# Delta block: products with the rows of w taken once with 64 columns instead of twice with 32

## The diff under test

The attention weights no longer have a tensor of their own. They are the third plane of `qk`, right behind the keys, so that for one token tile and head the 32 columns of keys and the 32 columns of weights are reached by one operand of 2x32. `att_w` and `carry` become one function `by_w`: 128 matmuls with 64 columns. `make_qp` and `make_mt` now read alternate groups of 32 columns of the two banks (the view `gram`) instead of the lower and the upper half. The semaphore `aw_made` is gone. `add_in` stays at 32 columns.

```diff
@@ -1513,7 +1513,7 @@
     xp = sb("xp", [P, 2, PAD + S])
     sg, bg = sb("sg", [P, 2, 3 * P]), sb("bg", [P, 2, NT, 9])
     tok = sb("tok", [P, 2, 3, NT, P])
-    qk, part_b, base = sb("qk", [P, 2, 2, NT, P]), sb("part_b", [P, 2 * S]), sb("base", [P, 2 * S])
+    qk, part_b, base = sb("qk", [P, 2, 3, NT, P]), sb("part_b", [P, 2 * S]), sb("base", [P, 2 * S])
     sq = sb("sq", [P, 2 * S])
     va, ra, ta = (sb(f"{n}a", [P, NT]) for n in ("v", "r", "t"))
     vb, rb, tb = (sb(f"{n}b", [P, 36]) for n in ("v", "r", "t"))
@@ -1522,7 +1522,7 @@
     by_v, by_k, rq, rq2, scale = sb("by_v", [P, G]), sb("by_k", [P, G]), sb("rq", [P, 2, G]), sb("rq2", [P, 2, G]), sb(
         "scale", [P, 3, NT])
     kq, qp = sb("kq", [P, 2, NCH, 2, 32]), sb("qp", [P, NCH, 32])
-    a_mask, A, TT, att = sb("a_mask", [P, G, 32]), sb("A", [P, G, 32]), sb("TT", [P, G, 32]), sb("att", [P, 2, G, 32])
+    a_mask, A, TT = sb("a_mask", [P, G, 32]), sb("A", [P, G, 32]), sb("TT", [P, G, 32])
     halves_tt = sb("halves_tt", [P, G, 2, 16])
     own_a, own_u, rank = sb("own_a", [P, 32, 32]), sb("own_u", [P, 32, 16]), sb("rank", [P, 256])
     a_rows = nc.dram_tensor("c_a_rows", (2, G, P, 32), F32, kind="Internal").ap()
@@ -1549,6 +1549,7 @@
     pairs = lambda a: a.rearrange("p (g i two) -> p g two i", two=2, i=HD2 // 2)
     flat = lambda a: a.rearrange("p j t c -> p (j t c)")
 
+    att = lambda b: qk[:, b % 2, 2, :, :].rearrange("p t (h c) -> p (t h) c", h=H2)
     seen = {}
 
     def after(eng, count, n):
@@ -1729,32 +1730,28 @@
                                          tile_position=(32 * c, 32 * c))
                 up(s.uw_made, last)
 
-            def across(count, lo, left, right):
+            def across(count, width, left, right):
                 for c in range(4):
                     if s.uw_rows.n > 1:
                         after(pe, s.uw_rows, s.uw_rows.n - 1)
                     for t in range(NT):
                         for h in range(H2):
                             n = 4 * t + c
-                            at = lo + 32 * (n // 2)
-                            last = pe.matmul(ps[rows(h), I0 + n % 2, at:at + 32], left(rows(c), 4 * t + h),
+                            at = width * (n // 2)
+                            last = pe.matmul(ps[rows(h), I0 + n % 2, at:at + width], left(rows(c), 4 * t + h),
                                              right(rows(c), t, h), start=True, stop=True, tile_position=(32 * c, 32 * h))
                     if c < 3:
                         up(s.uw_rows, last)
                 up(count, last)
 
-            def att_w(b):
+            def by_w(b):
                 after(pe, s.uw_copied, 2 * (b + 1))
-                across(s.aw_made, 0, lambda r, e: uw[r, e, 1, :], lambda r, t, h: att[r, b % 2, 4 * t + h, :])
-
-            def carry(b):
-                after(pe, s.aw_made, b + 1)
-                across(s.mt_made, S // 2, lambda r, e: uw[r, e, 1, :], lambda r, t, h: qk[r, b % 2, 1, t, rows(h)])
+                across(s.mt_made, 64, lambda r, e: uw[r, e, 1, :], lambda r, t, h: qk[r, b % 2, 1:3, t, rows(h)])
 
             def add_in(b):
                 after(pe, s.qp_done, b + 1)
                 after(pe, s.mt_done, b + 1)
-                across(s.n_made, 0, lambda r, e: qk[r, b % 2, 1, e // 4, rows(e % 4)],
+                across(s.n_made, 32, lambda r, e: qk[r, b % 2, 1, e // 4, rows(e % 4)],
                        lambda r, t, h: uw[r, 4 * t + h, 0, :])
 
             def scan(b, n):
@@ -1775,7 +1772,7 @@
                 for e in range(G):
                     at = slice(32 * (e // 2), 32 * (e // 2) + 32)
                     for c in range(4):
-                        last = pe.matmul(ps[rows(c), SC + e % 2, at], att[rows(c), b % 2, e, :], uw[rows(c), e, 0, :],
+                        last = pe.matmul(ps[rows(c), SC + e % 2, at], att(b)[rows(c), e, :], uw[rows(c), e, 0, :],
                                          start=e < 2, stop=False, tile_position=(32 * c, 32 * c), skip_group_check=True)
                 up(s.within, last)
                 used.o += 1
@@ -1904,8 +1901,7 @@
                 for b in due(n, 39):
                     values(b)
                 for b in due(n, 40):
-                    att_w(b)
-                    carry(b)
+                    by_w(b)
                 for b in due(n, 41):
                     add_in(b)
                 for b in due(n, 49):
@@ -2005,7 +2001,7 @@
             def squares(b):
                 after(act, s.rot_done, b + 1)
                 after(act, s.summed, b)
-                act.activation(sq[:], flat(qk[:, b % 2, :, :, :]), ACT.Square).then_inc(s.squared.sem, 1)
+                act.activation(sq[:], flat(qk[:, b % 2, 0:2, :, :]), ACT.Square).then_inc(s.squared.sem, 1)
 
             def copy_k(b):
                 after(act, s.k_turned, b + 1)
@@ -2267,19 +2263,19 @@
                 after(dve, s.mt_made, b - 1)
                 after(dve, s.squared, b - 1)
                 after(dve, s.k_weighed, b - 1)
-                up(s.cos_done, dve.tensor_tensor(halves(flat(qk[:, b % 2, :, :, :])), pairs(flat(tok[:, b % 2, 0:2, :, :])),
+                up(s.cos_done, dve.tensor_tensor(halves(flat(qk[:, b % 2, 0:2, :, :])), pairs(flat(tok[:, b % 2, 0:2, :, :])),
                                                  halves(w.cos[:]), ALU.mult))
 
             def add_half(b):
                 after(dve, s.cos_done, b + 1)
                 after(dve, s.sin_done, 2 * (b + 1))
-                out = flat(qk[:, b % 2, :, :, :])
+                out = flat(qk[:, b % 2, 0:2, :, :])
                 up(s.rot_half, dve.tensor_tensor(out, out, part_b[:], ALU.add))
 
             def add_base(b):
                 after(dve, s.rot_half, b + 1)
                 after(dve, s.base_done, b + 1)
-                out = flat(qk[:, b % 2, :, :, :])
+                out = flat(qk[:, b % 2, 0:2, :, :])
                 up(s.rot_done, dve.tensor_tensor(out, out, base[:], ALU.add))
 
             def norms(b):
@@ -2316,21 +2312,20 @@
             def make_att(b):
                 after(dve, s.o_made, b - 1)
                 up(s.att_done, dve.tensor_tensor(
-                    by_two(att[:, b % 2, :, :]), gram(1),
+                    by_two(att(b)), gram(1),
                     w.causal[:].unsqueeze(1).unsqueeze(1).to_broadcast([P, G // 2, 2, 32]), ALU.mult))
 
             def make_qp(b):
                 after(dve, s.mt_made, b + 1)
                 after(dve, s.o_made, b)
-                up(s.qp_done, dve.tensor_tensor(by_two(qp[:]), by_two(kq[:, b % 2, :, 1, :]), in_two(I0), ALU.subtract))
+                up(s.qp_done, dve.tensor_tensor(by_two(qp[:]), by_two(kq[:, b % 2, :, 1, :]), gram(1), ALU.subtract))
 
             def make_mt(b):
                 after(dve, s.mt_made, b + 1)
                 after(dve, s.g_eye, b + 1)
                 after(dve, s.scan_made, (NCH - 2) * b)
                 up(s.mt_done, dve.tensor_tensor(
-                    by_two(MT[:]), by_two(eye_g[:]),
-                    ps[:, I0:I0 + 2, S // 2:S].rearrange("p two (m c) -> p m two c", c=32), ALU.subtract))
+                    by_two(MT[:]), by_two(eye_g[:]), gram(0), ALU.subtract))
 
             def step(b, n):
                 after(dve, s.scan_made, (NCH - 2) * b + n)
```

More of the change, by code:

```diff
@@ L1493, in delta_block @@
         "a_out a_in u_set ranked added u_out tt_in tt_done")
-    (s.uw_made, s.uw_copied, s.aw_made, s.qp_done, s.mt_made, s.mt_done, s.n_made, s.n_copied, s.wide, s.g_mean,
+    (s.uw_made, s.uw_copied, s.qp_done, s.mt_made, s.mt_done, s.n_made, s.n_copied, s.wide, s.g_mean,
      s.g_copied, s.g_eye, s.scan_made, s.stepped, s.o_made, s.o_squared, s.o_summed, s.root_o, s.on_done, s.on_turned,
@@ L1497, in delta_block @@
      s.yn_done, s.y_turned, s.x_done_c, s.within, s.g_rows, s.uw_rows, s.o_rows) = s.new(
-        "uw_made uw_copied aw_made qp_done mt_made mt_done n_made n_copied wide g_mean g_copied g_eye scan_made "
+        "uw_made uw_copied qp_done mt_made mt_done n_made n_copied wide g_mean g_copied g_eye scan_made "
         "stepped o_made o_squared o_summed root_o on_done on_turned on_copied frac f_squared f_var f_seen f_turned "
```

## The program it belongs to

```python
A = -(kb @ jnp.swapaxes(k, -1, -2)) * strict_lower
for i in range(1, chunk):
    A = A.at[..., i, :i].add(jnp.einsum('...j,...jc->...c', A[..., i, :i], A[..., :i, :i]))
T = A + jnp.eye(chunk, dtype=A.dtype)
u = T @ v
w = T @ kb
...
def step(S, xs):
    qi, ki, ui, wi, g = xs
    attn = qi @ jnp.swapaxes(ki, -1, -2) * tril_inc
    u_t = ui - wi @ S
    o_i = qi @ S + attn @ u_t
    S_new = g[..., None, None] * S + jnp.einsum('bhck,bhcv->bhkv', ki, u_t)
    return (S_new, o_i)
```

## Baseline

| what | value |
|---|---|
| median of 3 runs | 2096.45 us (2087.66 to 2098.99) |
| the profiled execution, own time | 2095.86 us |
| its span | 2093.9 us |
| PE busy | 1700.0 us (81%), 18522 matmuls |
| VectorE busy | 1402.7 us (67%) |
| ScalarE busy | 964.3 us (46%) |
| GpSimd busy | 763.1 us (36%) |
| PE in the line that `att_w`, `carry` and `add_in` share (L1740) | 42.65 us, 3072 matmuls |
| share of the chain of waits on L1740, 1500 to 2025 us | 6.8% |
| share of that chain put down to "issue", same stretch | 9.7% |
| start of `att_w` to start of TensorE's next other work, 8th sequence | 1990.22 to 1995.95 us |
| the same for the 1st sequence | 1511.67 to 1516.62 us |

### Its profile

The page is one execution under the profiler, slowest core; times in us unless marked ns, Lnnn a source line. Parts: engine busy times, 40 slices in busy tenths (PEclk is TensorE's granted clock), DMA queues, the critical chain, the costliest instruction groups (busy, mean ns, idle before and its releaser), DMA issues. The chain is left out here.

```text
span 2093.9 us, 45764 instructions
## 1 busy us (share of the span) xinstructions
PE 1700.0 (81%) x18522; PEld 935.9 (45%) x18522; DVE 1402.7 (67%) x2818; ACT 964.3 (46%) x1664; POOL 763.1 (36%) x896
## 2 busy tenths in 40 slices
PE   4789999988678999999999999765567887777775
PEld 2222222222345555555555555433355655555443
DVE  4787777771478787788888886437465666575343
ACT  1377777776145566666656665412122222222111
POOL 2111111100155455545555554102755434535300
PEclk9799999999579999999999999975556676677666
DMA  6222222200011111111111111010110110011000
GB/s 194 62 62 62 62 62 61 62 2 1 10 41 29 29 34 29 29 34 29 39 42 29 29 24 24 11 43 16 26 28 7 27 28 17 22 33 28 17 7 10
DMA packets 89600, 73.38 MB, mean 35 GB/s; under 512 B 59696, under 2 KB 76208, under 8 KB 88368
## 3 DMA queue, kind: packets, MB, share of 16 engines
q1 hardware_dynamic: 87088, 66.27, 13.7%
q10 hardware_dynamic: 2304, 4.20, 0.6%
HBM read 28.11 MB, written 18.87 MB: 22 GB/s over the span
## 5 line engine op out<-in xcount | busy, mean ns | idle before, releaser
L662 DVE TENSOR_REDUCE a_negm<-ps 128x2 f32<-128x1024 f32 x256 | 310.2, 1224 | 99.4 <-PE ps L263 93.8
L489 ACT ACTIVATE a_prob<-ps 128x512 f32<-128x512 f32 x512 | 279.4, 600 | 106.6 <-PE ps L283 103.3
L1263 POOL TENSOR_TENSOR b_prob<-b_prob,b_rden 128x1024 f32<-128x1024 f32 x64 | 121.3, 1896 | 252.5 <-DVE b_rden L1346 252.5
L263 PE MATMUL ps<-a_kst,a_qst 48*128 48x512 bf16 x512 | 164.5, 420 | 29.1 <-DMA a_kst<-a_spill 16.7
L1256 POOL TENSOR_TENSOR b_rot<-b_rot,b_swap 128x1024 f32<-128x1024 f32 x64 | 150.6, 2353 | 96.3 <-DVE b_swap L1316 96.3
L283 PE MATMUL ps<-a_qst,a_kst 51*128 51x512 bf16 x512 | 167.0, 396 | 14.4 <-ACT a_prob L489 9.7
L1309 DVE TENSOR_TENSOR b_rot<-ps,b_direct 128x512 f32<-128x512 f32 x128 | 87.9, 687 | 84.5 <-ACT b_sq L1122 83.7
L307 PE MATMUL ps<-a_prob,a_va 128*32 128x512 f32 x1024 | 141.2, 624 | 1.9
L1250 POOL TENSOR_TENSOR b_rot<-b_rot,b_root 128x1024 f32<-128x1024 f32 x64 | 121.7, 1902 | 54.1 <-DVE b_root_t L1294 54.1
L868 PE MATMUL ps<-b_wqkv,b_h_in 128*128 128x512 f32 x256 | 128.5, 626 | 1.6 <-ACT b_v L1133 1.6
L2184 POOL TENSOR_TENSOR c_rank<-c_own_a,c_own_u 128x126 f32<-128x126 f32 (+22 forms) x248 | 97.5, 393 | 77.7 <-DMA c_own_a<-c_a_rows 60.0
(11 more groups left out here) (325 smaller groups left out, 3860.3 us busy)
## 6 DMA issues: line engine op xcount, KB each, us to landing
b_past<-b_v SPq DMA_DIRECT2D x16, 512.0 KB, 4.3
a_spill<-a_parts SPq DMA_DIRECT2D x48, 128.0 KB, 2.4
a_qst<-a_spill SPq DMA_DIRECT2D x32, 192.0 KB, 3.5
a_kst<-a_spill SPq DMA_DIRECT2D x32, 192.0 KB, 4.5
b_past<-b_v SPq DMA_DIRECT2D x16, 384.0 KB, 5.8
c_own_a<-c_a_rows SPq DMA_DIRECT2D x16, 256.0 KB, 3.7
a_spill<-a_parts SPq DMA_DIRECT2D x16, 192.0 KB, 2.9
a_spill<-a_parts SPq DMA_DIRECT2D x48, 64.0 KB, 2.1
```

The lines of the kernel that those rows point to most:

```text
L263: return pe.matmul(ps[:, SC + 2 * (i % 2) + a, :], qst[stack, b % 2, p, tile(qt)], kst[stack, b % 2, p, :], start=True, stop=True)
L489: act.activation(prob[:, q % 3, 2 * (i % 2) + a, :], ps[:, EX + a, :], ACT.Exp).then_inc(s.exp_done.sem, 1)
L662: up(s.maxed, dve.tensor_reduce(negm[:, b % 2, u % NT, :, u // NT], ps[:, lo:lo + 2, :], AX.X, ALU.max, negate=True))
L1263: up(s.weighted, pool.tensor_tensor(part, part, rden[:, n % 2, :].unsqueeze(2).to_broadcast([P, H1, P]), ALU.mult))
```

## Expected

The prediction took TensorE to bound the delta block, with the products with w on its path. About 2.7 us less a sequence, about 21 us for 8, times 0.7 gave about 15 us: 2081 us, range 2066 to 2099.

## Measured

The edit saved 0.88% of the run time.

| | before | after |
|---|---|---|
| median | 2096.12 us (6 runs) | 2076.27 us (6 runs, 2074.18 to 2081.31) |
| span of the profiled execution | 2093.9 us | 2072.2 us |
| PE busy, recorded matmuls | 1700.0 us, 18522 | 1686.5 us, 17498 |
| PE busy in the line of the products (L1740, after L1741) | 42.65 us, 3072 | 31.58 us, 2048 |
| start of the products with w to TensorE's next other work, sum of 8 sequences | 49.29 us | 21.53 us |

The medians differ by 19.85 us. The ratio of the runs is 0.9912, 95% interval 0.9892 to 0.9931: faster. Up to 1310 us TensorE is as busy as before (1151.80 and 1150.43 us). The sequences differ from there on. All counts here are of records.

The account below looks back on a forecast made before the run.

Parts of the forecast that it names:

- TensorE sets the pace, and the products with w are on its path: Delta block: TensorE busy 52.87 of 68 us, VectorE 42.70; work queued behind the products with w waits, the next projection first.
- The set of 64 columns takes 2.0 to 3.6 us plus 0.5 to 1.5 us of issue idle, in place of 5.0 to 6.3 us; 2.7 us less a sequence: Products with w: 2.5 to 5.1 us in place of 5.0 to 6.3, so 1 to 3.5 us less a sequence, mean about 2.7.
- the 21 us: Products with w: forecast saving over 8 sequences, from about 2.7 us less a sequence.
- the 15 us: Whole kernel: forecast gain at the end, 0.7 of about 21 us.
- All three terms: Products with w: old pair 5.0 to 6.3 us, new set 2.0 to 3.6 us, new issue idle 0.5 to 1.5 us.
- Half of the instructions, about half of the issue idle: Products with w: 3.09 us idle put down to issue in the 4th sequence; 0.5 to 1.5 us expected after.
- 0.7 of it arrives at the end: Whole kernel: scan steps and VectorE work between sequences set part of each period, so about 15 of 21 us arrives.
- Slower if the granted clock falls once TensorE has less to do: TensorE clock, 0.70 in the period, falls further: gain gone, or about 2108 us; slower by over 0.5% had chance 0.11.
- the two rates: 128 matmuls of 64 columns in `values`: 1.99 us at the good clock, 3.64 us where the clock was low.
- The strided PSUM reads of `make_qp` and `make_mt` cost the same: VectorE, ScalarE and the copy of uw keep the same work; these strided reads are of the same size.

Follow-up runs that it names:

- run 128: Not a follow-up run: in "a dense run 128 recorded pairs", run means a stretch of TensorE work, and 128 counts pairs of weight load and matmul.

## Afterwards

### Why the prediction was right, and which terms were off

- **The main cause.** The same products now come in half as many TensorE instructions, and in the sets of small matmuls that make the products with w TensorE could not get its instructions fast enough. Before, in these sets, the 128 matmuls between two pauses ran 1.6 to 2.1 us with their weight loads and TensorE then stood still for 1.4 to 2.1 us, until the next block of 256 instructions had been fetched: in ten kernels all 129 such pauses end 1.19 to 1.61 us after a 16 KiB packet of the instruction queue has ended. Thirty-two small matmuls put in far ahead moved every pause by 64 records, and 16 moved them by 32. A kernel that kept everything of the change but made each 64-column product as two of 32 took 2095.54 us against 2094.7 us before (ratio 1.0007, 0.9987 to 1.0027), so the whole gain of 19.85 us hangs on the instruction count. Leaving half of the columns out at the new count changed nothing that shows (2075.89 us, four runs, against 2076.27).

- **"TensorE sets the pace, and the products with w are on its path": right.** The sets of 8 sequences became 49.29 - 21.53 = 27.76 us shorter and the profiled span 21.7 us.

- **"The set of 64 columns takes 2.0 to 3.6 us plus 0.5 to 1.5 us of issue idle, in place of 5.0 to 6.3 us; 2.7 us less a sequence": right in direction, too small, and the 2.7 does not follow from its own terms.** The middles of the two ranges, 3.8 and 5.65 us, are 1.85 us apart. Eight times that is 14.8 us, and 0.7 of it 10.4 us, or 2086 us. The 2.7 us, the 21 us and the 15 us stand above what they were said to come from, and that the forecast came as near as it did is in part luck. The old pair took 4.95 to 7.52 us, 6.16 in the mean, since the three sequences that were looked at missed the two longest (7.52 and 7.36). The new set takes 1.66 to 3.78 us, pauses included, 2.69 in the mean (2.10 busy, 0.59 paused). That is 3.5 us less a sequence. All three terms were off to the same side of their middles: the old pair by 0.5 us, the new busy time by 0.7 and the new pauses by 0.4.

- **"Half of the instructions, about half of the issue idle": the step that was mis-sized.** The pauses in the sets fell from 20.79 to 4.71 us, to less than a quarter, where a half was forecast. A pause is not a fixed price per instruction. In a dense run it is the time until the next block of 128 pairs of weight load and matmul is there, 3.5 to 4.0 us after the last restart, less the time in which the 128 before ran. The pauses before were of two kinds. The first in a sequence, 6.18 us in seven sequences, was partly hidden: in six of the seven its packet had started before TensorE's wait for the copy of uw was over. The other fell with no wait to hide it, and was 14.61 us in the eight. The change took out the second kind whole. The first kind went to 4.71 us, and to 5.54 us in the kernel with half of the columns left out as well, since TensorE takes longer over 64-column matmuls before it comes to the pause. Of the 27.76 us the pauses are 20.79 - 4.71 = 16.08 us, and busy time in these stretches is 27.90 - 16.81 = 11.09 us. The busy part comes from the count for the most part: with the same columns in twice as many matmuls the line of the products and of `add_in` was busy 43.83 us, 42.65 before and 31.58 after. Start to start, pauses left out, a 32-column record took 11.9 ns in the mean before and a 64-column one 13.8 ns after. Against the 16.08 us stands one pause of 2.28 us that came up in `add_in` of the 7th sequence.

- **"0.7 of it arrives at the end": close.** By the medians it is 19.85 of 27.76 us, 0.72; by the spans of the two profiled executions, the later one the fastest of its six runs, 21.7 of 27.8 us, 0.78. The rest of this account is of these two. The start of `add_in` came only 83.70 - 59.59 = 24.1 us earlier in sum. The rest waits for `MT`, which VectorE makes after other work of its own queue; that wait on TensorE was absent before and is 5.9 us after. Another 5.1 us went back between the start of `add_in` and the next sequence's products (402.6 to 407.7 us in sum), and about 2.7 us came from the stretches ahead of the first set and behind the last. Of the 5.1 us, 2.4 stand behind the 7th sequence, where the new pause of 2.28 us fell. Which work took the others was not tested.

- **"Slower if the granted clock falls once TensorE has less to do": did not happen.** In the period of the 4th sequence it was 0.68 before and 0.67 after, over the whole run 0.843 and 0.852. In the products themselves it was 0.61 to 0.84 before and 0.65 to 1.00 after, higher in seven of the eight sequences; what share of the shorter busy time is due to that was not separated. The set of 64 columns was busy 2.10 us in the mean, near the better of the two rates the prediction had bracketed it with (2.0 and 3.6).

- **"The strided PSUM reads of `make_qp` and `make_mt` cost the same": right.** With the new placement and the two old sets the kernel took 2094.86 us, against 2094.7 before (ratio 1.0007, 0.9988 to 1.0026).

The total, 2076.27 us, is 4.7 us below the forecast of 2081 and inside 2066 to 2099. The gain was 19.85 us where 15 were forecast, and the change fell where the prediction gave the better chance (faster by over 0.5%, 0.58).

### What to carry to other kernels

Where TensorE works through hundreds of small matmuls, count instructions before columns: look for "issue" rows inside such sets, and see whether their spacing is 128 recorded matmuls. What a block costs depends on what stands around it: one whose fetch falls into a wait is cheap, one in the middle of a dense run is not. Operands laid side by side so that one weight load serves both halve the count, here at no cost in placement. After that, the next limit here is a wait for VectorE, so leaving out half of the columns as well brought nothing.

### What the runs showed of the hardware

- TensorE's instructions arrive in blocks of 256, in a dense run 128 recorded pairs of weight load and matmul; the semaphore instructions count too, and with them all 129 pauses of the ten kernels stand at number 193 or 194 of a block of the records. In a dense run of small tiles TensorE went on 3.47 to 4.02 us after the last restart (47 cases), that is 27 to 31 ns a pair. The 128 matmuls between need less: in the kernel that made each 64-column product as two of 32 they ran 1.48 us where the granted clock was 0.82, and 1.9 to 2.0 us where it was 0.59 to 0.64. The queue for instructions shows the same block in its packets (queue, kind: packets, MB, share). Before:

```profile
q8 instruction: 148, 2.42, 0.5%
```

  After:

```profile
q8 instruction: 140, 2.29, 0.5%
```

  1024 pairs less are 8 packets less, 256 instructions a packet. The Trainium skill, page "Runtime: NRT & Kernel Launch", section "Instruction fetch mechanics", gives a refill of 16 KiB blocks, 256 instructions; by that rule, the trace agrees on the size, with 2.42 MB in 148 packets. The same section calls the cost of crossing a block mostly hidden. Here the measurement decides otherwise: single crossings cost up to 2.13 us before, and 20.79 us in the sets of 8 sequences.
- Each f32 matmul of the small tiles stands twice in the records: 64 more in the program gave 128 more (18522 to 18650), 32 gave 64 and 16 gave 32. A count of instructions has to be taken from the records.
- The place of a pause can be moved by adding a few matmuls far ahead of it, 64 and 32 records forward as counted. So where the pauses fall in a small piece of TensorE work depends on the code ahead of it.
